# Second group's front moved ahead of the last accumulations, scores per token, and an end in halves

## The chip, the cores and the metric

One core of a Trainium2 chip runs the whole kernel in one launch. The metric is device time in microseconds, as the median of several executions; a profiled execution stands beside them. TensorE's clock has two levels, 1.2 and 2.4 GHz; the profile gives the granted clock as a share of 2.4.

## The reference

Three layers with residuals over x of 2048 tokens by 256: a feed-forward layer, an attention-like scan (Mamba-2), and the same feed-forward layer again with the same weights.

```python
x = x + 0.5 * ffn(layernorm(x), ...)
x = x + attn(layernorm(x), ...)
x = x + 0.5 * ffn(layernorm(x), ...)
# ffn: dense part and retrieved experts
queries = (h @ W_q).reshape(2, n, 64)
routing = einsum('tnd,tdk->tnk', queries, keys)      # 2 x 64 scores a token
scores2, idx2 = top_k(routing, 8)                    # then top 8 of the 8 x 8 sums
ew = silu(einsum('nh,nkh->nk', x, down_embed[indices])) * softmax(scores)
out = silu(x @ gate_w) * (x @ up_w) @ down_w + einsum('nk,nkh->nh', ew, up_embed[indices])
# attn: projection, causal convolution of 4 taps, silu, softplus(dt), chunked scan
# with decays exp(A dt), gate silu(z), RMS norm, output projection
```

The experts are computed densely: a weight per token and expert (512 of them, most of them zero) multiplies silu of the product with down_embed, and up_embed is accumulated over all.

## The kernel before

The five engines run programs of their own, written out by hand and tied by counting semaphores; what an engine does next is the order of its program. Each semaphore's count starts at a credit, so `nth(n)` is the n-th increment.

A feed-forward layer works in 4 blocks of 512 tokens (4 tiles of 128). A block has 12 units: 8 of the dense part (F, 128 of 1024 hidden columns each) and 4 of the experts (E, 128 of 512 each). `products(u)` on TensorE makes the unit's two products; ScalarE takes Silu of one, VectorE multiplies it by the other, ScalarE copies the high half (fp32r) of the result and POOL subtracts it to get the low half (`lo`); `accumulate(u - 2)` on TensorE then adds the unit into banks 4 and 5, as 12 matmuls (three combinations of halves for four tiles). After the last unit VectorE adds the banks into x (`finished`, line 614, one instruction a tile, semaphore `out`). The loop of a block is shifted by six units: units 0 to 5 of block i+1 run at the end of block i's body, so that the routing of block i+1 runs beside it.

Routing of a block: `raw_scores` (line 1456) multiplies keys by the block's queries, scores on partitions, into bank 6; ScalarE copies it to `rT` (line 969); `token_scores` (line 1461) transposes it by four tiles into bank 7; ScalarE copies that to `rtok` (line 973), and VectorE selects from there in ten parts (`routing`). The keys are f32 and a f32 matmul stands in the trace as two instructions; the weights and rows elsewhere are fp32r halves.

The scan works in 8 groups of two tiles (of 128 tokens). The front of a group is: normalized rows, four transposes (`transposed`, line 1535) into bank 0, high half by ScalarE (`hi_of`), low half by VectorE (`lo_of`, line 781), step sizes (`raw_dt`: on TensorE, 12 matmuls of 8 columns, then VectorE, line 819), five projections (`project`) with the convolution behind each, `softplus` in small VectorE steps (`sizes`), `step_sizes` (line 829), and POOL's `scan_in` (line 1295), which lays the step sizes on a diagonal for `decay_sums`. The tiles then run `tokens`, `within` (line 1602: 4 diagonal products of 128x128 and 8 heads), `from_before` and `to_after` (state in and out), `gate`, `gated_t`, `output`. A group's body holds the front of the next one.

The first group's front already runs beside the last block of the first feed-forward layer (`front_early`, `front_late`, after the units they name). The second group's front stands in `group(0, 0, True, False)`. Between the two, TensorE waits for `out` of all tiles (line 1669). There VectorE's order is: last product, `scan_in(1)` (line 789), `finished`, then in the group `weights_of(1, 0)` (line 791), `from_before(1)` (lines 803 and 809), `sums_of` for the last four tiles (line 475), `lo_of(1, 1)`, `scan_in(2)`, `raw_dt(1)` and the convolution. POOL's order is: last `lo`, `inputs(1)` (lines 1308 and 1312), `scan_in` of the second tile, `decayed(1)` (line 1318). The hand-written order on TensorE is:

```python
def group(b, q, front, prev):
    k, f, r = b * AG + 1, b + 1, 1 - q
    from_before(k, q, 0)
    if front:
        transposed(f)
    to_after(k)
    tokens(k + 1, b, q, 1)
    if front:
        raw_dt(f, r)
        project(f, r, 0)
    decay_sums(k + 1, 1)
    within(k, q, 0)
    gate(k + 1, q, 1)
```

At the end of the kernel ScalarE does, for the last unit, its Silu, then the high half of the unit before it, then its own; POOL subtracts both low halves; SyncE sends 4 tiles (512 KB) of x once four `out` are there (line 378).

## Time and profile before

| what | us |
|---|---|
| median of 3 executions | 744.42 (743.63 to 745.06) |
| the profiled execution: its own time | 745.32 |
| its span, first to last instruction | 743.4 |
| TensorE busy (matmul) | 663.7, 89% |
| VectorE busy | 576.1, 77% |
| ScalarE busy | 323.2, 43% |
| POOL busy | 298.8, 40% |

The mean granted clock is 0.971. The first feed-forward layer fills the span up to about 254 us, the scan to about 522, the second feed-forward layer the rest. The page names the engines PE (TensorE's matmuls), PEld (its weight loads), DVE (VectorE), ACT (ScalarE), POOL (GpSimd) and SP (SyncE). A row of the timeline gives start, duration, engine and line, and in brackets how long the engine stood idle ahead of it and who ended that. A row can hold several instructions (x12), merged.

### The profile page before, as it was taken

What the parts mean: (1) busy time and instruction counts of PE and PEld (TensorE: products, weight loads), DVE (VectorE), ACT (ScalarE), POOL (GpSimd) and SP (SyncE); (2) the same over time, 40 slices, a digit from 0 to 9 for tenths busy, and PEclk for the clock granted to TensorE, in tenths of its full rate; (3) what the DMA queues carried; (4) which work ended last, traced back from release to release, by engine and by line L of the source; (5) the groups of instructions that cost most, each with busy time, mean ns of one, the idle gap of its engine ahead of it and who ended that gap; (6) DMA issues with size and microseconds to landing.
All of it is one profiled execution on the core that took longest, in us unless ns stands there. A gap on an engine that the chain in (4) does not pass through costs nothing.

```text
span 743.4 us, 11945 instructions
## 1 busy us (share of the span) xinstructions
PE 663.7 (89%) x3728; PEld 535.0 (72%) x3728; DVE 576.1 (77%) x1421; ACT 323.2 (43%) x670; POOL 298.8 (40%) x214
## 2 busy tenths in 40 slices
PE   0678999999999988989898988989799999999996
PEld 0566788888889666757575756666587888888886
DVE  4999996897989567777696868775789995976941
ACT  3454423425335436454545556362453425334232
POOL 5255373455624514242323232332034542733632
PEclk9999999999999989999999999998999999999999
DMA  9101000000000000000000000000000000000000
GB/s 338 57 1 65 0 1 1 0 0 1 1 1 1 1 2 0 1 1 1 0 0 0 0 0 0 0 0 1 0 2 1 1 29 0 0 28 0 28 0 29
DMA packets 6275, 11.05 MB, mean 15 GB/s; under 512 B 736, under 2 KB 5088, under 8 KB 5856
## 3 DMA queue, kind: packets, MB, share of 16 engines
q1 hardware_dynamic: 6240, 10.62, 4.0%
q8 instruction: 18, 0.29, 0.2%
q14 instruction: 17, 0.14, 0.1%
HBM read 8.52 MB, written 2.10 MB: 14 GB/s over the span
## 4 chain that ended last, share of the span: by engine, by line
PE 40%; issue 25%; DVE 17%; POOL 13%; ACT 2%; SPq 1%; DVEq 1%; POOLq 0%; ACTq 0%
PE bank L1348 25%; PE bank L1483 10%; POOL workr L1221 3%; PE bank L1354 3%; POOL adiag L1300 3%; POOL work L1308 2%; POOL workr L1225 2%; POOL work L1233 2%; PE bank L1612 1%; POOL work L1312 1%; DVE equal L558 1%; DVE work L582 1%; DVE work L464 1%; DVE rs L416 1%; DVE equal L555 1%
## 5 line engine op out<-in xcount | busy, mean ns | idle before, releaser
L1221 POOL TENSOR_TENSOR workr<-work,workr 128x512 fp32r<-128x512 f32 x64 | 90.2, 1410 | 167.8 <-ACT workr L950 167.8
L1483 PEld LDWEIGHTS bank<-wd,workr 128*128 128x128 f32 x768 | 99.4, 190 | 10.3 <-DVE x L620 3.4
L1483 PE MATMUL bank<-wd,workr 128*128 128x256 f32 x768 | 103.3, 284 | 2.9 <-DVE x L620 1.5
L1348 PE MATMUL bank<-workr,wg 128*128 (+1 forms) x384 | 103.7, 405 | 1.4 <-DVE work L582 1.4
L1348 PE MATMUL bank<-workr,wu 128*128 (+1 forms) x384 | 98.3, 392 | 0.0
L950 ACT ACTIVATE workr<-work 128x512 fp32r<-128x512 f32 x64 | 40.4, 631 | 132.7 <-DVE work L582 116.7
L773 DVE SCALAR_TENSOR_TENSOR work<-work,small 128x256 f32<-128x256 f32 x120 | 82.7, 689 | 17.6 <-ACT hist L1101 15.8
L1354 PE MATMUL bank<-cst,work 128*128 128x128 f32 (+1 forms) x400 | 64.0, 284 | 33.6 <-DVE work L464 25.1
L1354 PEld LDWEIGHTS bank<-cst,work 128*128 128x128 f32 (+1 forms) x400 | 47.7, 146 | 62.4 <-issue 44.8
L1348 PEld LDWEIGHTS bank<-workr,wu 128*128 128x128 f32 x384 | 72.8, 190 | 15.6
L1348 PEld LDWEIGHTS bank<-workr,wg 128*128 128x128 f32 x384 | 69.3, 190 | 17.3 <-issue 3.9
L1348 PE MATMUL bank<-workr 128*128 128x256 f32 (+2 forms) x432 | 74.9, 317 | 6.8 <-DVE workr L783 4.8
L582 DVE SCALAR_TENSOR_TENSOR work<-work,bank 128x512 f32<-128x512 f32 x64 | 43.7, 683 | 40.4 <-PE bank L1348 22.4
L1348 PEld LDWEIGHTS bank<-workr 128*128 128x128 f32 x432 | 60.8, 200 | 12.4 <-DVE workr L783 6.1
L1225 POOL TENSOR_TENSOR workr<-work,workr 128x512 fp32r<-128x512 f32 x32 | 41.4, 1295 | 64.7 <-ACT workr L962 64.7
L1483 PEld LDWEIGHTS bank<-ue,workr 128*128 128x128 f32 x384 | 49.5, 191 | 9.4 <-POOL workr L1225 7.3
L1483 PE MATMUL bank<-ue,workr 128*128 128x256 f32 x384 | 52.0, 286 | 4.4 <-POOL workr L1225 4.4
L1233 POOL TENSOR_TENSOR work<-work 128x512 f32<-128x512 f32 x32 | 51.2, 1618 | 2.9 <-DVE work L537 2.4
L1348 PE MATMUL bank<-workr,de 128*128 (+1 forms) x192 | 52.3, 407 | 0.0
L1308 POOL TENSOR_TENSOR work<-work 128x512 f32<-128x512 f32 x16 | 21.4, 1338 | 74.8 <-ACT work L1128 74.8
L944 ACT ACTIVATE work<-bank 128x512 f32<-128x512 f32 x64 | 37.7, 589 | 19.6 <-PE bank L1348 19.3
L1318 POOL TENSOR_TENSOR state<-state,work 64x512 f32<-64x512 f32 x16 | 17.7, 1104 | 70.1 <-PE bank L1348 70.0
(147 smaller groups left out, 1200.9 us busy)
## 6 DMA issues: line engine op xcount, KB each, us to landing
x<-in_u SPq DMA_DIRECT2D x4, 512.0 KB, 6.8
out<-x SPq DMA_DIRECT2D x4, 512.0 KB, 3.0
work<-in_wu SPq DMA_DIRECT2D x1, 1024.0 KB, 5.8
work<-in_wg SPq DMA_DIRECT2D x1, 1024.0 KB, 7.8
work<-in_wd SPq DMA_DIRECT2D x1, 1024.0 KB, 11.8
work<-in_win SPq DMA_DIRECT2D x1, 640.0 KB, 3.6
work<-in_de SPq DMA_DIRECT2D x1, 512.0 KB, 11.0
work<-in_ue SPq DMA_DIRECT2D x1, 512.0 KB, 11.7
```

The lines of the kernel that those rows point to most:

```text
L582: v.scalar_tensor_tensor(gu[:, f % 2, :], TG[:, f % 2, :], 2.0, bank[pair("F", f) + 1][:, :], ALU.mult, ALU.mult)\
L773: w = v.scalar_tensor_tensor(dst, U[:, p % 2, k:k + AT], convw[:, c, k:k + 1], dst, ALU.mult, ALU.add)
L944: s.activation(TG[:, f % 2, :], bank[pair("F", f)][:, :], ACT.Silu).then_inc(S["tg"], 1)
L950: s.activation(gus[:, HI, f % 2, :], gu[:, f % 2, :], ACT.Copy).then_inc(S["guh"], 1)
L1221: gp.tensor_tensor(gus[:, LO, n % 2, :], gu[:, n % 2, :], gus[:, HI, n % 2, :].bitcast(fp32), ALU.subtract)\
L1225: gp.tensor_tensor(coefs[:, LO, n % 2, :], coef[:, n % 2, :], coefs[:, HI, n % 2, :].bitcast(fp32), ALU.subtract)\
L1233: gp.tensor_tensor(W[:, g, :].rearrange("p (x j) -> p x j", j=NKEY), ekey[:, g, 0:NKEY].unsqueeze(1).to_broadcast([P, XKEYS, NKEY]), exn[: ...
L1300: gp.tensor_tensor(adiag[g][:, :].rearrange("p (h l) -> p h l", h=NH), tri_incl.unsqueeze(1).to_broadcast([P, NH, P]), a[:, q, g, :].unsqu ...
L1308: gp.tensor_tensor(hb(xdt[:, g, :]), hb(xtok[:, :]), per_head(dt[:, q, g, :]), ALU.mult).then_inc(S["xdt"], 1)
L1348: last = nc.tensor.matmul(out, lhsT, rhs, start=n == 0, stop=n == len(pairs) - 1)
L1354: last = nc.tensor.transpose(o, t, ident[0:n, 0:n])
L1483: last = nc.tensor.matmul(o, lhsT, rhs, start=u % NU == 0 and m == 0 and g % 2 == 0, stop=u == NU - 1 and m == 2, skip_group_check=True)
```

## The change

- Scores per token: `raw_scores` is gone. `token_scores` multiplies each tile of queries by the keys directly, as four f32 matmuls with the queries as the stationary operand, into bank 7. For blocks after the first ScalarE first copies the block's queries to a tile of their own, `qblk`; in the first block TensorE reads them where they are. The tile `rT` and two semaphores go.
- The second group's front: its four transposes are issued ahead of the last accumulation of the first feed-forward layer, its `raw_dt` and first projection right behind that accumulation; `group(0, ...)` leaves them out. TensorE's wait for `out` of all tiles moves behind `within(1)`, which moves ahead of `from_before(1)`. ScalarE's `hi_of(1, 1)` moves ahead of the group, and its `sizes` and `conv_in` ahead of `tokens(2)`. VectorE does `weights_of(1, 0)` and `lo_of(1, 1)` ahead of `finished`, and `raw_dt(1)` ahead of `from_before(1)`. POOL does `scan_in` of the second tile ahead of `inputs(1)`.
- The end: in the last block of a layer ScalarE copies the third expert unit's high half before the Silu of the last. In the second layer the last low half is VectorE's, with a semaphore of its own; the last accumulation counts `ecol` at half and at the end, `finished` starts its first two tiles at the half, and SyncE sends the last four tiles in two parts.

The diff, cut to its core:

```diff
@@ -117,7 +117,7 @@
         gu = part("ffn", 2, BT)
-        rT = part("ffn", BT)
+        qblk = part("ffn", BT)
         rtok = part("ffn", GT, P)
@@ -228,9 +228,9 @@
         FFN_SEMS = {
-            "pe": ("hps", "qps", "rps", "rtps", "pps", "lps", "gps", "ups", "ecol", "gcol"),
-            "act": ("h", "q", "rT", "rtok", "exy", "tp", "tg", "guh", "coh"),
-            "dve": ("xn", "hl", "dxy", "exn", "w", "gu", "coef", "out"),
+            "pe": ("hps", "qps", "rtps", "pps", "lps", "gps", "ups", "ecol", "gcol"),
+            "act": ("h", "q", "qblk", "rtok", "exy", "tp", "tg", "guh", "coh"),
+            "dve": ("xn", "hl", "dxy", "exn", "w", "gu", "coef", "col_last", "out"),
             "pool": ("outer", "gul", "col")}
@@ -373,10 +373,13 @@
-            with sync.Fori(0, BLOCKS) as i:
+            with sync.Fori(0, BLOCKS - 1) as i:
                 sync.wait_ge(ffn_s[1]["out"], nth(i * GT + GT))
                 sync.dma_start(ov[:, ds(i * GT, GT), :], x[:, ds(i * GT, GT), :]).then_inc(out_sent, 16)
-            sync.wait_ge(out_sent, 16 * BLOCKS)
+            for t in (TILES - GT, TILES - GT // 2):
+                sync.wait_ge(ffn_s[1]["out"], nth(t + GT // 2))
+                sync.dma_start(ov[:, t:t + GT // 2, :], x[:, t:t + GT // 2, :]).then_inc(out_sent, 16)
+            sync.wait_ge(out_sent, 16 * (BLOCKS + 1))
@@ -609,14 +612,25 @@
                 if not more:
-                    finished(i, S, L)
-
-            def finished(i, S, L):
+                    if L == 1:
+                        lo_of_last(i, S)
+                    finished(i, S, L, L == 1)
+
+            def lo_of_last(i, S):
+
+                n = EC - 1
+                dve.wait_ge(S["coh"], nth(i * EC + EC))
+                v.tensor_tensor(coefs[:, LO, n % 2, :], coef[:, n % 2, :], coefs[:, HI, n % 2, :].bitcast(fp32), ALU.subtract)\
+                    .then_inc(S["col_last"], 1)
+
+            def finished(i, S, L, halves=False):
                 for g in range(GT):
...
                         dve.wait_ge(S["ecol"], nth(i * EC + EC))
+                    if halves and g == GT // 2:
+                        dve.wait_ge(S["ecol"], nth(i * EC + EC + 1))
                     v.scalar_tensor_tensor(x[:, t, :], bank[4 + g // 2][:, DM * (g % 2):DM * (g % 2 + 1)], 0.25, x[:, t, :],
@@ -659,6 +673,8 @@
                     scan_in(1)
+                    weights_of(1, 0)
+                    lo_of(1, 1)
@@ -865,21 +881,23 @@
                     norm()
-                weights_of(k, 0)
                 if prev:
+                    weights_of(k, 0)
                     norm()
                     from_before(k, b, q, 0, norm)
                 else:
+                    raw_dt(f)
                     from_before(k, b, q, 0)
...
                 norm()
-                if front:
+                if front and prev:
                     lo_of(f, r)
...
                 if front:
-                    raw_dt(f)
+                    if prev:
+                        raw_dt(f)
                     conv(f, r, 0, chains)
@@ -964,9 +982,8 @@
                 if part == 0:
-                    act.wait_ge(S["rps"], nth(i + 1))
                     act.wait_ge(S["rtps"], nth(i))
-                    s.activation(rT[:, :], bank[6][:, :], ACT.Copy).then_inc(S["rT"], 1)
+                    s.activation(qblk, qT[:, ds(i * BT, BT)], ACT.Copy).then_inc(S["qblk"], 1)
                 elif part == 1:
@@ -978,21 +995,23 @@
-            def step(u, i, S):
+            def step(u, i, S, last=False):
...
                     hidden_hi(before[2], S, before[1])
+                if last:
+                    experts_hi(before[2], S, before[1])
                 (hidden if kind == "F" else experts)(j, S, n)
-                if before and before[0] == "E":
+                if before and before[0] == "E" and not last:
                     experts_hi(before[2], S, before[1])
...
                 for u in range(START, NU + START * more):
-                    step(u, i, S)
+                    step(u, i, S, u == NU - 1 and not more)
                     if more:
@@ -1026,9 +1045,8 @@
                 step(0, 0, S)
-                scores(0, S, 0)
+                scores(0, S, 1)
                 step(1, 0, S)
-                scores(0, S, 1)
                 step(2, 0, S)
@@ -1157,12 +1175,17 @@
                 k, f, r = b * AG + 1, b + 1, 1 - q
-                if front:
+                if front and prev:
                     hi_of(f, r)
-                tokens(k + 1)
-                if front:
+                    tokens(k + 1)
                     sizes(f)
                     conv_in(f, r, 0)
+                elif front:
+                    sizes(f)
+                    conv_in(f, r, 0)
+                    tokens(k + 1)
+                else:
+                    tokens(k + 1)
                 exponents(k + 1, 1)
@@ -1200,6 +1223,7 @@
             tokens(1)
+            hi_of(1, 1)
             group(0, 0, True, False)
@@ -1242,7 +1266,7 @@
-            def ffn_block(i, S, more, first=False, late=(), front=None):
+            def ffn_block(i, S, more, first=False, late=(), front=None, last=False):
                 for u in range(NU):
@@ -1254,7 +1278,8 @@
                         outer(i + 1, S, (0, 1))
-                lo(NU - 1, i, S)
+                if more or not last:
+                    lo(NU - 1, i, S)
                 if more:
@@ -1275,7 +1300,7 @@
                         ffn_block(i, ffn_s[L], True)
-                    ffn_block(BLOCKS - 1, ffn_s[L], False)
+                    ffn_block(BLOCKS - 1, ffn_s[L], False, last=True)
@@ -1327,9 +1352,9 @@
             ffn(0)
-            inputs(1, 0, 0, 0)
             pool.wait_ge(ffn_s[0]["pps"], nth(BLOCKS * EC))
             scan_in(0, 0, (1,))
+            inputs(1, 0, 0, 0)
             group(0, 0, True, False)
@@ -1391,9 +1416,8 @@
                 pe.wait_ge(S["q"], nth(4))
-                raw_scores(0, S)
+                token_scores(0, S, True)
                 products(1, 0, S, True)
-                token_scores(0, S)
                 products(2, 0, S, True)
@@ -1423,7 +1447,7 @@
                 if u == NU + 2:
-                    pe.wait_ge(ffn_s[0]["rT"], nth(BLOCKS))
+                    pe.wait_ge(ffn_s[0]["hl"], nth(BLOCKS * KD))
                     transposed(0, True)
@@ -1452,26 +1476,35 @@
                     tokens(1, 0, 0, 0)
-
-            def raw_scores(i, S):
-
-                pe.wait_ge(S["rT"], nth(i))
-                mm(bank[6][:, :], [(keys[:, :], qT[:, ds(i * BT, BT)])]).then_inc(S["rps"], 1)
-
-            def token_scores(i, S):
-
-                pe.wait_ge(S["rT"], nth(i + 1))
+                    pe.wait_ge(att_s["lx"], nth(1))
+                    transposed(1)
+                elif u == NU + 1:
+                    raw_dt(1, 1)
+                    project(1, 1, 0)
+
+            def token_scores(i, S, first=False):
+
                 pe.wait_ge(S["rtok"], nth(i))
-                transposes([(cols(bank[7], g), cols(rT, g)) for g in range(GT)]).then_inc(S["rtps"], 1)
-
-            def accumulate(u, i, S):
+                if first:
+                    q = qT[:, 0:BT]
+                else:
+                    pe.wait_ge(S["qblk"], nth(i))
+                    q = qblk
+                for g in range(GT):
+                    last = mm(cols(bank[7], g), [(cols(q, g), keys[:, :])])
+                last.then_inc(S["rtps"], 1)
+
+            def accumulate(u, i, S, end=False):
...
                 else:
-                    pe.wait_ge(S["col"], nth(j * EC + (n + 1)))
+                    if end:
+                        pe.wait_ge(S["col_last"], nth(1))
+                    else:
+                        pe.wait_ge(S["col"], nth(j * EC + (n + 1)))
                     lhs, w, s = coefs, ue, S["ecol"]
@@ -1482,6 +1515,8 @@
                                                 stop=u == NU - 1 and m == 2, skip_group_check=True)
+                    if end and g == GT // 2 - 1:
+                        last.then_inc(s, 1)
                 last.then_inc(s, 1)
@@ -1511,8 +1546,6 @@
             def ffn_block(i, S, more, first=None):
-                if more:
-                    raw_scores(i + 1, S)
                 for u in range(START, NU + START * more):
@@ -1522,7 +1555,7 @@
                     for u in range(NU - LAG, NU):
-                        accumulate(u, i, S)
+                        accumulate(u, i, S, S is ffn_s[1] and u == NU - 1)
                         if first:
@@ -1626,16 +1659,20 @@
                 k, f, r = b * AG + 1, b + 1, 1 - q
+                if not prev:
+                    within(k, q, 0)
+                    pe.wait_ge(ffn_s[0]["out"], nth(TILES))
                 from_before(k, q, 0)
-                if front:
+                if front and prev:
                     transposed(f)
                 to_after(k)
                 tokens(k + 1, b, q, 1)
-                if front:
+                if front and prev:
                     raw_dt(f, r)
                     project(f, r, 0)
                 decay_sums(k + 1, 1)
-                within(k, q, 0)
+                if prev:
+                    within(k, q, 0)
                 gate(k + 1, q, 1)
@@ -1666,7 +1703,6 @@
             ffn(0)
-            pe.wait_ge(ffn_s[0]["out"], nth(TILES))
             pe.wait_ge(prep, PREPARED + 1)
```

## Rows read from the trace of the kernel before

**Rows 1.** Stretch, length; busy PE, PEld, DVE, ACT, POOL; clock, DMA share, GB/s
```profile
560.00:737.00 177.00, 173.09 (x1034) 151.18 (x1033) 132.73 (x266) 63.96 (x104) 83.11 (x58) 1.00 0.03 9
```
**Rows 2.** Timeline of TensorE, the head of a block and one step without scores
```profile
119.23 1.60 PE L1483 MATMUL bank<-wd,workr 128*128 128x256 f32 x12
...
124.64 1.67 PE L1483 MATMUL bank<-wd,workr 128*128 128x256 f32 x12
...
604.67 1.60 PE L1483 MATMUL bank<-wd,workr 128*128 128x256 f32 x12
...
608.85 1.60 PE L1483 MATMUL bank<-wd,workr 128*128 128x256 f32 x12
```
**Rows 3.** Timeline of TensorE, within() of the first scan group
```profile
278.36 1.05 PE L1609 MATMUL bank<-diagD,work 128*128 128x128 f32 x8
...
279.25 1.90 PE L1612 MATMUL bank<-work 128*128 128x64 f32 x16
```
**Rows 4.** Timeline of TensorE, waits in the first block of either layer
```profile
41.15 2.51 PE L1348 MATMUL bank<-workr,wg 128*128 128x512 f32 x6 [1.35 <-DVE work L582]
...
558.73 1.65 PE L1348 MATMUL bank<-workr,wq 128*128 128x512 f32 x6 [2.35 <-DVE workr L679]
```
**Rows 5.** Timeline of the hand-over, all engines
```profile
252.41 1.68 PE L1483 MATMUL bank<-ue,workr 128*128 128x256 f32 x12
...
252.73 1.05 POOL L1308 TENSOR_TENSOR work<-work 128x512 f32<-128x512 f32 x1 [2.00 <-ACT work L1128]
...
255.61 1.12 PE L1348 MATMUL bank<-state,work 64*128 64x512 f32 x2 [1.51 <-DVE x L620]
...
262.36 0.66 DVE L783 TENSOR_TENSOR workr<-bank,workr 128x512 fp32r<-128x512 f32 x1
...
263.07 3.80 PE L1348 MATMUL bank<-workr 128*128 128x8 f32 x18 [2.10 <-DVE workr L783]
...
280.39 0.17 DVE L829 TENSOR_TENSOR work<-work,negA 128x16 f32<-128x16 f32 x1
```
**Rows 6.** Durations of two lines, min, median and max in ns
```profile
L794 DVE TENSOR_TENSOR work<-work x16: 1217/1226/2360, 255.5 to 510.2; 128x1024 f32<-128x1024 f32 x16
...
L1318 POOL TENSOR_TENSOR state<-state,work x16: 1037/1040/1916, 256.8 to 514.7; 64x512 f32<-64x512 f32 x16
```
**Rows 7.** Busy time by stretch, the hand-over; columns as in rows 1
```profile
250.00:260.00 10.00, 8.49 (x42) 5.31 (x41) 4.82 (x8) 3.06 (x7) 6.59 (x5) 0.84 0.00 0
...
260.00:270.00 10.00, 7.90 (x29) 5.55 (x28) 6.07 (x32) 2.63 (x8) 2.09 (x2) 0.67 0.00 1
...
270.00:280.00 10.00, 10.00 (x67) 7.82 (x65) 7.56 (x28) 5.55 (x14) 1.04 (x1) 0.98 0.01 2
```
**Rows 8.** Timeline of the scan, four step-size exponents, and raw_dt with a projection
```profile
291.33 0.21 ACT L1155 ACTIVATE work<-bank 128x48 f32<-128x48 f32 x1
...
298.52 2.33 PE L1348 MATMUL bank<-workr 128*128 128x8 f32 x18 [0.46 <-DVE workr L783]
...
325.84 0.21 ACT L1155 ACTIVATE work<-bank 128x48 f32<-128x48 f32 x1
...
429.54 0.21 ACT L1155 ACTIVATE work<-bank 128x48 f32<-128x48 f32 x1
...
463.08 0.21 ACT L1155 ACTIVATE work<-bank 128x48 f32<-128x48 f32 x1
```
**Rows 9.** Timeline of the end, and busy time by stretch while the output leaves
```profile
729.30 1.59 PE L1483 MATMUL bank<-ue,workr 128*128 128x256 f32 x12
...
733.95 2.51 POOL L1225 TENSOR_TENSOR workr<-work,workr 128x512 fp32r<-128x512 f32 x2 [1.98 <-ACT workr L962]
...
734.25 0.63 ACT L962 ACTIVATE workr<-work 128x512 fp32r<-128x512 f32 x1 [0.37 <-PE bank L1483]
...
735.27 3.14 PE L1483 MATMUL bank<-ue,workr 128*128 128x256 f32 x24 [1.12 <-POOL workr L1225]
...
741.00:741.50 0.50, 0.00 (x0) 0.00 (x0) 0.00 (x0) 0.00 (x0) 0.00 (x0) 0.92 0.97 330
```

## The prediction

> **What bounds the kernel now.** I read the page first, then a table of busy time by stretches, then the timeline at four places: the head of a feed-forward block, the hand-over from the first feed-forward layer to the scan, one steady scan group, and the last 15 us. The page's first part shows TensorE as the busiest engine by far, and in the table the steady blocks of the second layer keep it busy for 173.1 of 177 us at full clock [rows 1]. So TensorE time taken out of a steady block is nearly all time gained. The profiled execution took 745.32 us for its span of 743.4; it lies 0.90 us above the median of the runs, 744.42. I take each difference from that execution and apply it to the median.
>
> Two places are bound otherwise. In the first block of each layer TensorE waits for VectorE, for 1.35 us before products(2) and for 2.35 us before the last query [rows 4]. In the hand-over TensorE stands 1.51 us for the sums of the last tiles and 2.10 us for the low half of the second group's rows, and works long stretches at 1.2 GHz [rows 5, 7].
>
> **Scores per token.** Per block the edit removes one f32 matmul of 512 columns (two instructions), four transposes and the wait between them, and adds four f32 matmuls of 128 columns (eight instructions). Head of a steady block now: from one accumulation (119.23) to the next (124.64) 5.41 us; the same step without scores, 604.67 to 608.85, takes 4.18 [rows 2]. So the scores cost 1.23 us, or 1.30 with the accumulation behind them, which is 0.07 longer. The nearest row to what comes in is the diagonal product of the scan, four f32 matmuls of 128x128 in eight instructions, 0.89 us to the next start, 1.05 busy [rows 3]. That saves 0.34 to 0.41; I take 0.36. If the last of the eight must drain and a seam of 0.2 is added, nothing is saved, so the ends are 0 and 0.41. Six blocks follow another block: 6 x 0.36 = 2.2 us (0 to 2.5). In the two first blocks I take 0, since VectorE sets both [rows 4]; if VectorE there were free, up to 0.8. ScalarE copies a block of queries from SBUF where it copied scores from PSUM, the same 128x512 elements, so its queue is as long as before; VectorE and POOL see only earlier scores.
>
> The Trainium skill speaks against this trade: "FP8 and Floating Point Precision", section TensorE Precision Notes, has true FP32 at four passes, and "TensorE: Matmul & The Clock Gate", Terms, has the transpose mode four times faster for FP32. By that the array streams 4 x 512 + 4 x 128 columns before and 4 x 4 x 128 after; an estimate from these pages is 512 columns less, 0.21 us a block and 1.3 us in six.
>
> **The hand-over.** In times of the trace of before. TensorE's last twelve accumulations start at 252.41 [rows 5]. Four transposes of the second group's rows now stand before them (0.4 us), so they end near 254.5. VectorE meanwhile runs scan_in(1), then weights_of(1,0), then lo_of(1,1), and only then the last tiles' sums. weights_of took 2.36 us there, beside a POOL instruction, and 1.22 as a rule [rows 6], so I bound it by these two. It will lie beside POOL's inputs(1), so I take it nearer the upper end; lo_of adds 0.7 [rows 5]. The low half is there between 254.8 and 255.9; I take 255.7. So TensorE stands 1.2 us, where it stood 1.51: the wait is renamed, not removed. The sums of the last tiles are queued behind it and end near 257.1, 1.5 us late. Their only reader is TensorE's from_before(1), which stands behind raw_dt, the first projection and within(1), so this costs nothing as long as these three take over 1.4 us.
>
> raw_dt and project take 2.33 us at full clock (eighteen instructions [rows 8]), 3.80 in the hand-over now [rows 5]. within takes 0.89 + 1.90 [rows 3], from_before 1.12 [rows 5]. So VectorE gets its yoff input at 255.7 + 2.3 + 2.8 + 1.1 = 261.9. It stands idle before that, about 4 us behind its raw_dt: a new wait. Then the state: POOL's decay of it takes 1.04 [rows 6], VectorE's sum of 128x512 or less some 0.7, so bn_stats begin at 263.7. From there VectorE runs on without stops. VectorE was busy 6.07 + 7.56 us between 260 and 280 [rows 7], of which 1.0 (lo_of, and raw_dt by my estimate 0.35) has moved forward, and some 0.3 lies behind 280; so 12.9 us of work carry it to the step sizes at 276.6, where it now arrives at 280.39 [rows 5]. That is 3.8 us earlier. TensorE is earlier by more (it no longer runs raw_dt, projection and gate behind each other there), so VectorE's queue sets the end of this group. POOL: the second adiag goes into the gap in which POOL waits for the tokens, 2.00 us [rows 5], about as long as the instruction, and no longer stands before the first state decay; I take nothing for it, 0.1 if it overhangs. ScalarE's hi_of(1,1) (0.6) falls in a gap.
>
> The clock decides what of the 3.8 is left. Over 250 to 260 it was 0.84 and over 260 to 270 0.67 [rows 7]: 3.2 and 6.6 us at 1.2 GHz, after TensorE had stood 1.51 and 2.10 us. The second wait is gone. The first is nearly as long as before, and what follows is raw_dt, whose moving operand is only eight wide, so I expect one fall of 3.2 us, in which TensorE loses half, 1.6. Hand-over: 3.8 - 1.6 = 2.2 us gained; ends 3.8 (no fall) and 0.5 (both falls stay, 3.2 + 6.6 halved, less what VectorE would cover).
>
> **The end.** ScalarE now copies the third expert chunk's high half before it looks for the last products. It waits only for the accumulation that starts at 729.30 and takes 1.59, so it starts near 731 and ends before 732. POOL's subtraction (two in 2.51 from 733.95, so 1.25 each) is then done by 733, not 735.2; TensorE's next accumulation starts where the former ends, 734.15, and not at 735.27 [rows 9]. The last high half is still copied at 734.25 to 734.88; VectorE subtracts it in 0.7 instead of POOL in 1.25: 735.65. So the last accumulation starts at 735.7. Before, it started 1.6 before the end of the pair (735.27 + 3.14), at 736.8 or, as the ends overlap, a little sooner: 1.0 us gained (0.6 to 1.1). The first two sums no longer wait for the second six matmuls, half of some 1.5: 0.7 gained (0.4 to 0.7). The output is then sent in two parts. SBUF to HBM moved 330 GB/s [rows 9], 512 KB in 1.5 us; half of it is on its way when the last sum is done: 0.7 gained, 0 if a second transfer costs as much again as it spares. Together 2.4 us (1.0 to 2.6). In the first layer the same reordering is hidden: decay_sums stands on TensorE before that accumulation; I take 0.
>
> **Sum.** 2.2 + 2.2 + 2.4 = 6.8. 744.42 - 6.8 = 737.6; the profiled execution by itself 738.5.
>
> **The rivals.**
> 1. No fall of the clock in the hand-over (the fall needs idle and thin work to meet). For it: the second wait is gone. Against it: 1.2 us idle and raw_dt stay. 1.6 more: 736.0. Chance 0.22.
> 2. Both falls stay, or VectorE's 4 us wait for from_before is longer. For it: narrow and 64-wide matmuls follow each other. Hand-over 0.5: 739.3. Chance 0.15.
> 3. Scores are a bad trade: the eight instructions cost near what they replace, 0 to 0.2 saved. For it: 1.05 busy and a seam of 0.2. Against it: the spacing of 0.89. It gives 738.2 to 739.8, middle 739.0. The skill's rule above is inside it. Chance 0.12.
> 4. The scan's period. Groups with a stretch of low clock take 34.51 us (291.33 to 325.84), the one without 33.54 (429.54 to 463.08) [rows 8]. Moved work can lay such stretches elsewhere: two more or two fewer are 1.9 us either way, 735.7 or 739.5. Chance 0.08.
> 5. Slower than before: the f32 weight loads of the scores are not hidden, each of the eight pays 0.19 for the load and 0.27 for the matmul, 3.7 us a block. That is 2.4 us more than the 1.30 removed, 14 us in six blocks, less 4.6 elsewhere: 754. It decides once the eight take over 2.1 us. Against it: 0.89 for eight of the same shape. Chance 0.02.
> The forecast as it stands has 0.41.
>
> **Numbers.** The ends of the unknown costs: lowest 744.42 - (2.5 + 3.8 + 2.6) = 735.5, with two slow stretches fewer 733.6; highest 744.42 - (0 + 0.5 + 1.0) = 742.9, all bad ends at once. I leave that corner and the lowest out: 734.0 to 741.3. A change below 0.2% (1.5 us) can't be told from none here; faster means below 742.9. Rival 5 gives slower 0.02; same needs nearly every bad end, 0.03; faster 0.95.
>
> **What would show it.** Scores: from accumulation to accumulation over a block's head near 5.05 us, not 5.41; no wait of ScalarE for scores' matmul. Hand-over: TensorE's wait for the low half near 1.2 us, its clock low once, the second group's step sizes some 2.2 us earlier than 280.39 after the gain of the three blocks before is taken off (so near 277). A VectorE idle of some 4 us in front of its yoff. End: TensorE waits at most 0.2 us before either of its last accumulations, VectorE subtracts, two transfers, last data 2.4 us nearer to the last products. I would be wrong if the low half came after 257, if the sums of the last tiles held from_before up, or if the scan's groups changed their length.

## The result, and the profile after

The changed kernel takes 738.96 us, the median of four runs (738.25 to 739.43), beside 744.23 us for the kernel before (four runs, 743.63 to 745.06). The ratio is 0.9931, with a 95% interval from 0.9916 to 0.9946: 5.3 us faster. The forecast was 737.6. Sixteen executions of the changed kernel in three series, later ones included, run from 734.25 to 739.43 with a median of 738.35.

The profiled execution took 739.43 for a span of 737.6; before it was 745.32 for 743.4. Of its page, the busy times and the granted clock in 40 slices:

```profile
PE 658.6 (89%) x3744; PEld 537.5 (73%) x3744; DVE 573.5 (78%) x1422; ACT 322.1 (44%) x668; POOL 298.4 (40%) x213
...
PEclk9997999999999989999999999998999999999999
```

Its stretches; the columns are those of [rows 1]:

```profile
50.00:60.00 10.00, 6.68 (x22) 5.22 (x21) 7.95 (x30) 5.86 (x10) 4.52 (x3) 0.68 0.00 0
...
250.00:260.00 10.00, 8.99 (x58) 7.55 (x58) 4.58 (x9) 4.83 (x10) 6.09 (x4) 0.92 0.00 0
260.00:270.00 10.00, 10.00 (x47) 6.59 (x45) 4.85 (x22) 2.79 (x8) 3.13 (x3) 0.91 0.00 1
270.00:280.00 10.00, 7.22 (x37) 5.58 (x37) 9.79 (x39) 5.59 (x15) 1.56 (x2) 0.83 0.01 2
...
330.00:340.00 10.00, 9.54 (x54) 7.13 (x53) 5.95 (x24) 4.62 (x10) 2.40 (x3) 0.83 0.01 2
...
400.00:410.00 10.00, 9.82 (x53) 7.55 (x54) 6.15 (x25) 4.02 (x10) 2.11 (x2) 0.83 0.00 0
...
470.00:480.00 10.00, 10.00 (x44) 6.19 (x42) 7.17 (x28) 5.28 (x12) 1.16 (x2) 0.83 0.00 0
...
555.00:731.00 176.00, 171.40 (x1032) 151.12 (x1033) 134.35 (x270) 63.45 (x103) 82.30 (x58) 1.00 0.03 9
```

The second layer is as full as it was [rows 1]. In the hand-over the two slices that had a clock of 0.84 and 0.67 [rows 7] now have 0.92 and 0.91, but the third fell from 0.98 to 0.83. The slice 50 to 60, in the first layer's first block, stands at 0.68: 1.2 GHz from 53.6 to 60.4. The new scores lie in that block too, so they are a suspect; the profiles of e_end and e_front below, which have the old scores, fall there as well (54.4 to 57.8, behind waits of 3.33 and 3.31 us).

The timeline after, TensorE at a block's head and in the first block, then the hand-over on all engines, and the end:

```profile
54.24 2.93 PE L1373 MATMUL bank<-workr,wq 128*128 128x512 f32 x6 [3.32 <-DVE workr L695]
...
249.22 0.69 DVE L594 SCALAR_TENSOR_TENSOR work<-work,bank 128x512 f32<-128x512 f32 x1 [0.56 <-ACT work L974]
...
254.29 1.05 POOL L1333 TENSOR_TENSOR work<-work 128x512 f32<-128x512 f32 x1 [0.36 <-ACT work L1146]
...
254.39 1.68 PE L1516 MATMUL bank<-ue,workr 128*128 128x256 f32 x12
...
254.41 2.01 DVE L810 TENSOR_TENSOR work<-work 128x1024 f32<-128x1024 f32 x1
...
255.41 1.91 POOL L1337 TENSOR_TENSOR work<-work 128x512 f32<-128x512 f32 x1
256.34 0.68 DVE L799 TENSOR_TENSOR workr<-bank,workr 128x512 fp32r<-128x512 f32 x1
256.94 1.40 DVE L634 SCALAR_TENSOR_TENSOR x<-bank,x 128x256 f32<-128x256 f32 x4
...
257.07 3.01 PE L1373 MATMUL bank<-workr 128*128 128x8 f32 x18 [1.00 <-DVE workr L799]
...
264.69 0.69 DVE L819 TENSOR_TENSOR work<-bank,work 128x512 f32<-128x512 f32 x1 [5.61 <-PE bank L1373]
...
274.85 0.66 PE L1379 MATMUL bank<-cst,work 128*128 128x128 f32 x4 [2.78 <-DVE work L833]
...
279.27 0.17 DVE L845 TENSOR_TENSOR work<-work,negA 128x16 f32<-128x16 f32 x1
...
659.36 1.59 PE L1516 MATMUL bank<-wd,workr 128*128 128x256 f32 x12
...
663.54 1.05 PE L1373 MATMUL bank<-keys,work 128*128 128x128 f32 x8
664.35 1.68 PE L1516 MATMUL bank<-wd,workr 128*128 128x256 f32 x12
...
729.41 4.79 PE L1516 MATMUL bank<-ue,workr 128*128 128x256 f32 x36
...
731.77 0.69 DVE L623 TENSOR_TENSOR workr<-work,workr 128x512 fp32r<-128x512 f32 x1 [0.84 <-ACT workr L980]
...
733.53 1.47 DVE L634 SCALAR_TENSOR_TENSOR x<-bank,x 128x256 f32<-128x256 f32 x4 [1.07 <-PE bank L1516]
734.31 1.11 SPq L381 DMA_DIRECT2D out<-x  x2
```

Read it in three pieces. The head of a block takes 664.35 - 659.36 = 4.99 us, where it took 5.41 [rows 2]. At the end the three last accumulations follow each other without a gap (36 matmuls in 4.79), where [rows 9] had a wait of 1.12; VectorE does the last subtraction and its four sums begin before TensorE has ended. In the hand-over TensorE stands 1.00 for the low half instead of 1.51 and 2.10 [rows 5], and the second group's step sizes stand at 279.27, not 280.39. Not in the forecast is the wait of 2.78 at 274.85, for VectorE's gated product.

To see where the time goes I cut each profile at the same VectorE instructions, which never change place in its order: the first gated product, the ninth (late in the first block), the last of the layer (249.22 above), the second group's step sizes (279.27), the first variance of the scan, its last, then the same three of the second layer, and the end of the span. All in us, worked out from their starts:

| | first block, layer 1 | to its last product | to step sizes | to first variance | scan | into layer 2 | first block | to its last product | end |
|---|---|---|---|---|---|---|---|---|---|
| before | 44.39 | 162.87 | 32.73 | 12.11 | 229.80 | 14.56 | 42.61 | 153.92 | 10.01 |
| after | 46.37 | 162.19 | 30.05 | 13.04 | 228.11 | 14.58 | 42.15 | 153.09 | 7.36 |

So -2.65 at the end, -1.29 in the second layer, -2.68 up to the step sizes of which 0.93 is given back at once, -1.69 in the scan, -0.68 in the first layer's later blocks, and +1.98 in its first block; the first gated product itself starts 0.26 later. The scan's 1.69 goes with two groups fewer with a stretch of low clock: after has three (the slices at 330, 400 and 470), before had five, beside one in the last group that both have. Two of those of before that have no partner after:

```profile
300.00:310.00 10.00, 10.00 (x45) 6.38 (x44) 7.35 (x26) 5.09 (x12) 1.27 (x2) 0.83 0.01 2
...
370.00:380.00 10.00, 10.00 (x47) 6.26 (x46) 7.40 (x26) 5.21 (x12) 1.14 (x2) 0.86 0.00 0
```

### The profile page after: what moved, and what is told of

It reads as the page before. It is cut to its first block, busy times and chain, and to the rows that moved or that the text cites. A ratio compares the mean times of both kernels' runs of the same rounds, so it can differ in the third digit from the quotient of the medians.

```text
span 737.6 us, 11962 instructions
## 1 busy us (share of the span) xinstructions
PE 658.6 (89%) x3744; PEld 537.5 (73%) x3744; DVE 573.5 (78%) x1422; ACT 322.1 (44%) x668; POOL 298.4 (40%) x213
## 4 chain that ended last, share of the span: by engine, by line
PE 40%; issue 26%; DVE 17%; POOL 13%; ACT 2%; SPq 1%; DVEq 1%; POOLq 0%; ACTq 0%
PE bank L1373 25%; PE bank L1516 11%; POOL workr L1245 3%; POOL adiag L1325 3%; PE bank L1379 2%; POOL work L1333 2%; POOL workr L1249 2%; POOL work L1257 2%; POOL work L1337 1%; DVE work L467 1%; PE bank L1645 1%; DVE rs L421 1%; DVE work L585 1%; DVE work L773 1%; DVE workr L695 1%
## 5 line engine op out<-in xcount | busy, mean ns | idle before, releaser
L1373 PE MATMUL bank<-workr,wg 128*128 (+1 forms) x384 | 102.2, 402 | 3.0 <-DVE work L585 3.0
L968 ACT ACTIVATE workr<-work 128x512 fp32r<-128x512 f32 x64 | 40.4, 632 | 139.3 <-DVE work L585 123.3
L1379 PE MATMUL bank<-cst,work 128*128 128x128 f32 (+1 forms) x368 | 58.8, 284 | 35.8 <-DVE work L467 25.0
L1379 PEld LDWEIGHTS bank<-cst,work 128*128 128x128 f32 (+1 forms) x368 | 43.2, 145 | 62.3 <-issue 42.2
L1325 POOL TENSOR_TENSOR adiag<-cst,work 128x1024 f32<-128x1024 f32 x16 | 32.2, 2028 | 37.8 <-DVE work L845 37.8
## 6 DMA issues: line engine op xcount, KB each, us to landing
work<-in_wd SPq DMA_DIRECT2D x1, 1024.0 KB, 12.7
```

Source lines behind the costliest of these rows:

```text
L968: s.activation(gus[:, HI, f % 2, :], gu[:, f % 2, :], ACT.Copy).then_inc(S["guh"], 1)
L1325: gp.tensor_tensor(adiag[g][:, :].rearrange("p (h l) -> p h l", h=NH), tri_incl.unsqueeze(1).to_broadcast([P, NH, P]), a[:, q, g, :].unsqu ...
L1373: last = nc.tensor.matmul(out, lhsT, rhs, start=n == 0, stop=n == len(pairs) - 1)
L1379: last = nc.tensor.transpose(o, t, ident[0:n, 0:n])
```

## The experiments

The theory under test is the forecast's: three independent gains of 2.2, 2.2 and 2.4 us, of which the second is limited by one fall of the clock that thin work behind a wait brings. The rival is that the hand-over gained nothing lasting, since a later wait or a fall elsewhere takes it back, and that the rest of the gain is scores and end. Each ratio is to runs of the kernel before on the same chip and in the same series; these had medians of 743.94, 743.84 and 743.89 us.

**One part alone, and the changed kernel again.** e_scores is the kernel before with the scores per token alone:

```diff
-                transposes([(cols(bank[7], g), cols(rT, g)) for g in range(GT)]).then_inc(S["rtps"], 1)
+                for g in range(GT):
+                    last = mm(cols(bank[7], g), [(cols(q, g), keys[:, :])])
+                last.then_inc(S["rtps"], 1)
```

> The kernel before with the scores per token alone. Theory (the edit is worth its price at the head of a block, and lengthens one idle time in the first block): each of the four heads that TensorE bounds takes 0.4 us less, 1.6 in all; if the longer idle of TensorE in the first block of the first layer (3.3 us where it was 1.7) brings the clock down there at every execution, 2.2 us are lost, and the kernel is 0 to 1 us slower than before. Rival (that fall was chance): no low clock between 53 and 61 us, and the kernel is 1.6 to 2.1 us faster than before.

Measured: 741.61 us (739.38 to 745.29, ten runs), ratio 0.9966 [0.994, 0.9991]. Its head of a block on TensorE:

```profile
660.44 1.60 PE L1481 MATMUL bank<-wd,workr 128*128 128x256 f32 x12
...
664.62 1.05 PE L1346 MATMUL bank<-keys,work 128*128 128x128 f32 x8
665.43 1.68 PE L1481 MATMUL bank<-wd,workr 128*128 128x256 f32 x12
```

Again 4.99 us, and the eight instructions take 0.81 to the next start. Its cuts read 162.10, 42.16 and 153.06 where before has 162.87, 42.61 and 153.92: 0.77 + 0.45 + 0.86 = 2.1 us. The gain of the scores is shown. The clock did not do what either side of the expectation says: in this profile it is low from 54.7 to 58.1, and the first block takes 45.27 us, 0.88 more than before, yet the kernel is 2.3 us faster by its median.

e_front is the kernel before with the hand-over alone:

```diff
+                elif u == NU + 1:
+                    raw_dt(1, 1)
+                    project(1, 1, 0)
```

> The kernel before with the second group's front moved alone. Theory: the second group's step sizes come 2 to 3 us earlier relative to the last expert product of the first layer, with one stretch of low clock behind raw_dt; the whole is 1.5 to 3 us faster. Rival (the gain seen in the scan is due to where low-clock stretches happened to lie): this kernel has five groups with such a stretch as before, and less than 1 us is gained.

Measured: 743.3 us (740.48 to 744.46, ten runs), ratio 0.9983 [0.9961, 1.0005]: no difference that ten runs can show. Its profile, timeline of TensorE and the slice:

```profile
256.84 2.32 PE L1358 MATMUL bank<-workr 128*128 128x8 f32 x18 [1.00 <-DVE workr L785]
...
260.45 3.51 PE L1627 MATMUL bank<-work 128*128 128x64 f32 x16
```

```profile
260.00:270.00 10.00, 10.00 (x32) 6.18 (x31) 2.69 (x7) 0.69 (x3) 1.42 (x2) 0.53 0.00 1
```

raw_dt runs at full clock behind its wait of 1.00, and the clock then falls under the 64-wide matmuls, which take 3.51 instead of 1.90 [rows 3], and is 0.53 over the whole slice. In that execution the order of the change gained nothing: 32.79 us to the step sizes, 32.73 before. The rival has its gain right (0.6 us) and its reason wrong: this profile has three such groups in the scan, not five.

e_end is the kernel before with the end alone:

```diff
+                if last:
+                    experts_hi(before[2], S, before[1])
                 (hidden if kind == "F" else experts)(j, S, n)
```

> The kernel before with the end alone. Theory: 2.65 us faster, as read from the two traces between the last expert product's accumulation and the end of the span (10.84 against 8.19), and the rest of the trace is as before within 0.1 us if the clock's falls are tied to the program. Rival (falls are chance): other parts of the trace differ by 1 us or more from the kernel before though their program is the same.

Measured: 741.83 us (741.5 to 743.88, ten runs), ratio 0.9985 [0.9966, 1.0003]; the last cut of its profile is 7.44, not 10.01. The interval of the ratio still holds 1, but the cut is 7.36 to 7.45 in every profile that has the end in halves, and 9.97 to 10.01 in those without. The rest of its profile speaks for the rival: 45.14 in the first block beside 44.39 and 31.33 to the step sizes beside 32.73, in parts that the edit leaves alone. A place that the trace resolves to 0.1 us is better judged there than by the whole time.

e_again is the changed kernel once more, in the same series.

> The changed kernel once more, unchanged, for a second profile. Theory (low-clock stretches are set by the program): low clock again at 53 to 61 us, at 67 to 71, and in three scan groups, time 738.3 to 739.4. Rival (chance of the execution): the stretches lie elsewhere, and their number in the scan differs.

Measured: 735.77 us (734.25 to 739.23, six runs), ratio 0.9904 [0.987, 0.9938]. The three parts alone give 2.3 + 0.6 + 2.1 = 5.0 us by their medians; the whole gives 8.2 here and 5.3 in the first comparison. Its hand-over, TensorE and VectorE, and the slice:

```profile
254.93 2.32 PE L1373 MATMUL bank<-workr 128*128 128x8 f32 x18 [1.00 <-DVE workr L799]
...
271.12 0.66 PE L1379 MATMUL bank<-cst,work 128*128 128x128 f32 x4 [2.77 <-DVE work L833]
```

```profile
260.96 0.69 DVE L819 TENSOR_TENSOR work<-bank,work 128x512 f32<-128x512 f32 x1 [4.04 <-PE bank L1373]
...
275.38 0.17 DVE L845 TENSOR_TENSOR work<-work,negA 128x16 f32<-128x16 f32 x1
```

```profile
260.00:270.00 10.00, 8.35 (x25) 3.36 (x24) 8.58 (x34) 4.60 (x9) 4.20 (x4) 1.00 0.01 2
```

Same program, same waits of 1.00 and 2.77 us, and no fall at all: 28.30 us to the step sizes. It had a long one at 40.6 to 47.4 instead, in the first block. So where the clock falls differs between executions of one kernel. The spans of the two profiles lie 5.1 us apart, and 4.7 of it are in three cuts: the first block (44.34 beside 46.37), the step sizes and the cut behind them.

**Without the hand-over.** e_nofront is the changed kernel with the hand-over of before (scores and end stay):

```diff
-                elif u == NU + 1:
-                    raw_dt(1, 1)
-                    project(1, 1, 0)
```

> The changed kernel with its hand-over put back: scores and end stay. Theory (the three parts add up, and chance of the clock is the rest): from the last expert product of the first layer to the second group's step sizes 31.3 to 32.8 us, as in the three profiles without the move, where the changed kernel shows 28.3 to 30.1; time 739.0 to 740.0, so 1.5 to 3 us slower than the changed kernel. Rival (the move gives nothing, as its run alone at 0.9983 of before may say): the same time as the changed kernel within 0.7 us.

Measured: 739.6 us (736.84 to 740.62, four runs), ratio 0.9945 [0.9926, 0.9964]; 31.69 us to the step sizes. Its median is 1.25 above the 738.35 of the changed kernel, and the intervals overlap. Over profiles: four without the move have 32.73, 31.74, 31.33 and 31.69, mean 31.87; six with it have 30.05, 28.30, 32.79, 30.18, 29.90 and 28.29, mean 29.92. That is 1.95 gained up to the step sizes, with a 95% interval from 0.2 to 3.7 by the scatter of these ten. The next cut is 12.10 to 12.11 in the four; in the six it is 12.09 and 12.10 in two, and 12.89 to 13.22 in four, so that a mean of 0.65 goes back: 1.3 net. By the same scatter the net gain lies between -0.4 and 3.0, so that it is earlier at the step sizes is shown, and that something lasts is not. The rival stands for this order; the next versions bear on it.

**Mending what was late.** In the changed kernel VectorE stands idle for 4 to 5.6 us before its yoff (its multiplication of from_before's product) and then works almost without a stop, so e_sums lets it take the norm work of the next tiles into that idle stretch:

```diff
                     raw_dt(f)
-                    from_before(k, b, q, 0)
                     sums_of(TILES - GT, GT, ffn_s[0]["out"])
                     ch.wait()
+                    norm()
+                    from_before(k, b, q, 0)
```

> The changed kernel with VectorE's bn_stats of the last tiles and their aggregation ahead of from_before(1), where VectorE stands idle for 5.6 us. Theory (VectorE's queue, not TensorE, sets the end of this group): its 2.0 us leave the path, the second group's step sizes come 1.5 to 2.0 us earlier at equal clock (26.3 to 28.3 after the last expert product), 1 to 2 us faster in all. Rival (TensorE sets it): the step sizes stay at 28.3 or more, and the time stays that of the changed kernel.

Measured: 737.06 us (734.28 to 739.86, five runs), ratio 0.9909 [0.9878, 0.994]; 28.01 to the step sizes, but 13.23 behind them. Not to be told from the changed kernel by its time. The expected 1.5 to 2.0 us at equal clock are not there: the changed order has 28.30 in e_again and 28.29 in f_whole, where the clock held behind raw_dt as it did here, so 0.3 is gained. VectorE's idle time before yoff did fall, from 4.04 to 2.02, but its work behind now lies beside POOL's two instructions of 1.04 (begun 264.08) and 1.11 (265.20):

```profile
264.08 1.32 DVE L789 SCALAR_TENSOR_TENSOR work<-work,small 128x256 f32<-128x256 f32 x1
...
265.32 1.02 DVE L763 TENSOR_SCALAR work<-work 128x16 f32<-128x16 f32 x1
```

In e_again the same two take 0.84 and 0.16. That is 1.3 of the 2.0 us that were moved.

e_both also lets VectorE make the low half before weights_of:

```diff
                     scan_in(1)
-                    weights_of(1, 0)
                     lo_of(1, 1)
+                    weights_of(1, 0)
```

> As the one with the sums ahead, and besides lo_of(1,1) ahead of weights_of(1,0) on VectorE. Theory: TensorE's wait for the low half (1.0 us) goes, raw_dt starts 1.0 us sooner, and with it everything up to from_before(1); 0.5 to 1.0 us less than with the sums alone, and fewer falls of the clock behind it. Rival (weights_of now comes too late for within(1)): TensorE waits there for weights_of instead, nothing is gained.

Measured: 733.33 us (732.34 to 736.52, four runs), ratio 0.987 [0.9845, 0.9896]. f_both is the same kernel on another chip:

> The version with both reorderings on VectorE once more, beside the changed kernel. Theory: TensorE goes through the hand-over without a stop, so the clock seldom falls there, and the version is 2 to 4 us faster than the changed kernel, near 734. Rival (733.33 was luck with the clock): within 1 us of the changed kernel.

Measured: 732.54 us (728.92 to 737.17, six runs), ratio 0.9864 [0.9837, 0.9891]. Its timeline, TensorE and then VectorE:

```profile
252.92 1.68 PE L1517 MATMUL bank<-ue,workr 128*128 128x256 f32 x12
254.57 2.33 PE L1374 MATMUL bank<-workr 128*128 128x8 f32 x18
256.74 1.05 PE L1643 MATMUL bank<-diagD,work 128*128 128x128 f32 x8
...
270.46 0.66 PE L1380 MATMUL bank<-cst,work 128*128 128x128 f32 x4 [2.46 <-DVE work L833]
```

```profile
253.83 0.69 DVE L799 TENSOR_TENSOR workr<-bank,workr 128x512 fp32r<-128x512 f32 x1 [0.93 <-ACT workr L1107]
254.44 1.63 DVE L810 TENSOR_TENSOR work<-work 128x1024 f32<-128x1024 f32 x1
...
260.61 0.69 DVE L819 TENSOR_TENSOR work<-bank,work 128x512 f32<-128x512 f32 x1 [0.91 <-PE bank L1374]
...
274.72 0.17 DVE L845 TENSOR_TENSOR work<-work,negA 128x16 f32<-128x16 f32 x1
```

TensorE passes from the last accumulation to raw_dt without standing, VectorE's idle stretch before yoff has shrunk from 4.04 to 0.91, and the step sizes come after 26.97 us (27.44 in e_both). The intervals of both series lie below that of the changed kernel of the last series (0.9933 [0.9914, 0.9951], f_after below): this version beats both kernels. The interval of e_again (0.987 to 0.9938) is wide enough to overlap, but eight of the ten executions of this version are below all sixteen of the changed kernel. From the last product to the first variance it takes 40.2 and 39.1 us, the changed kernel 43.1, 40.4 and 43.1. Between f_both and e_again, the two with no fall of the clock there, lie 1.3 us: so much is the order's, and the rest of the distance is falls that did not come. The scan's cut is shorter too, 226.49 and 222.98 instead of 227.8 to 228.4; in f_both the last group, slice 500 to 510, has a clock of 1.00, where f_after has 0.66. Whether that follows from where the first group begins or is the chance of two executions stays open.

f_lo has the second edit alone, without that of e_sums:

> The changed kernel with lo_of(1,1) ahead of weights_of(1,0) alone. Theory (TensorE's 1.0 us wait and the thin raw_dt behind it bring the clock down; with the wait gone it mostly holds): step sizes 27.3 to 28.5 us after the last expert product, 1 to 3 us faster than the changed kernel. Rival (the sums' place is what pays in the version with both): as the changed kernel.

Measured: 736.32 us (734.07 to 737.14, four runs), ratio 0.9906 [0.9881, 0.993]; 28.00 to the step sizes and 13.48 behind them. Its four executions lie below all six of the changed kernel on the same chip (f_after, 738.16 to 739.25), by 2.3 us in the medians and as its theory has it, but not below those of e_again. So the low half's place pays in this series; the sums' place alone can't be told from the changed kernel, and the two together beat it by far more than the noise. With e_sums TensorE still stands 1.00 for the low half; with f_lo it doesn't, but VectorE is idle for 2.93 before its yoff.

f_after is the changed kernel in the last series:

> The changed kernel unchanged, for more executions beside the next two kernels. Theory (its time scatters with where the clock falls, 734.3 to 739.4 so far): a median between 736 and 738.5, a ratio of 0.990 to 0.993. Rival (the two medians so far, 738.96 and 735.77, are two kinds of chip): a median near one of them with a spread under 1 us.

Measured: 738.66 us (738.16 to 739.25, six runs), ratio 0.9933 [0.9914, 0.9951]: the first comparison again. That lies just outside the expected 736 to 738.5, and with a spread of 1.1 us near the rival: that chips differ in what they make of this kernel is not excluded. The six of e_again, on one chip too, spread from 734.25 to 739.23.

**The first block.** The profile after lost 1.98 us there. e_fill computes the up product of unit 3 twice in the first layer's first block, six matmuls of repeated work just before the wait of 3.32; no part of the computation is left out.

```diff
-                products(3, 0, S, True)
+                products(3, 0, S, True, L == 0)
```

> The changed kernel with six matmuls more in the first block of the first layer: one product of unit 3 is computed twice, in a stretch where TensorE waits 1.7 to 3.3 us for VectorE anyway. Theory (TensorE's idle time there decides whether the clock falls behind it, and the fall costs up to 2.2 us as the products behind it are on the path): the low stretch between 53 and 61 us is gone or harmless, the first block ends at 84.8 to 85.0 as in the shortest profile, mean time 0 to 1 us less. Rival (the fall has nothing to do with idle time): low clock there all the same, and the time not changed.

Measured: 736.71 us (734.55 to 737.36, four runs), ratio 0.9892 [0.9871, 0.9913]. TensorE there, and the slice:

```profile
54.14 1.67 PE L1373 MATMUL bank<-workr,wq 128*128 128x512 f32 x6 [0.43 <-DVE workr L695]
```

```profile
50.00:60.00 10.00, 9.57 (x55) 8.20 (x54) 9.14 (x31) 6.22 (x10) 4.94 (x3) 1.00 0.00 0
```

The wait is 0.43, the clock stays at 1.00 in this slice, and six matmuls of 512 columns that took 2.93 take 1.67. The first block is 44.41 us, not 46.37. But the changed kernel itself has 44.34 in e_again and 44.74 in f_after, with the fall elsewhere, and e_again has a wait of 0.44 there without the repeated work. An earlier fall shortens this wait: it is 3.3 where the clock held up to it, 1.7 behind a short fall at 42 (before, f_after), 0.44 behind e_again's long one. e_fill too has a short fall, at 41.2 to 44.6. So one profile doesn't show that the filling is what kept the clock up; by the time it can't be told from the changed kernel. What it does show is that six matmuls more cost nothing there, since TensorE stood there for VectorE.

**The end in one piece.** f_whole is the changed kernel with its new order of the low halves but one count, four sums and one transfer for the last four tiles:

```diff
-            for t in (TILES - GT, TILES - GT // 2):
-                sync.wait_ge(ffn_s[1]["out"], nth(t + GT // 2))
...
-                    finished(i, S, L, L == 1)
+                    finished(i, S, L)
```

> The changed kernel with the last tiles in one piece: the last accumulation counts once, the four sums start together, one transfer of 512 KB. Theory (halves give 0.7 us at the sums and 0.7 at the transfer, the low halves' order 1.0 to 1.2): from the last expert product to the end of the span 8.7 to 8.9 us, where the changed kernel shows 7.4 and the kernel before 10.0. Rival (a second transfer costs what it spares): 8.1 or less.

Measured: one run, 735.61 us, which says nothing on 2 us. The timeline at its end, for a span of 733.8:

```profile
724.05 4.79 PE L1513 MATMUL bank<-ue,workr 128*128 128x256 f32 x36
...
728.88 1.42 DVE L631 SCALAR_TENSOR_TENSOR x<-bank,x 128x256 f32<-128x256 f32 x4 [1.78 <-PE bank L1513]
730.49 0.38 SPq L378 DMA_DIRECT2D out<-x  x1
```

From the end of the last matmul to the end of the span it takes 733.8 - 728.84 = 5.0 us, as before (743.4 - 738.41, [rows 9]); with halves 737.6 - 734.20 = 3.4. The last cut is 10.01 before, 8.92 here and 7.36 to 7.45 with halves: 1.1 for the order, 1.5 for the halves. The trace divides the halves further: the sums end 0.8 us behind TensorE instead of 1.5, and the span ends 2.6 us behind the sums instead of 3.5.

## Why the forecast came out, and which steps of it missed

**The sum.** 738.96 lies 1.4 above the 737.6 and inside the range from 734.0 to 741.3. The parts are 2.1 to 2.3 for the scores (forecast 2.2), 2.6 for the end (2.4), and for the hand-over 1.3 net (2.2), of which even the sign is not shown by itself: 6.1 instead of 6.8. The term that was too large is the hand-over's. The rest of the distance is inside the scatter that the clock brings: the median of another series of the same kernel was 735.77.

**Scores.** The head of 4.99 against a forecast of 5.05 confirms the price per block, 0.42, just beyond the good end of the bounds, as the eight instructions take 0.81 to the next start and not the 0.89 of the nearest row; rival 3 (a bad trade) falls, and rival 5 (weight loads not hidden) too. The Trainium skill's "FP8 and Floating Point Precision", section TensorE Precision Notes, with four passes for true FP32, gave an estimate of 0.21 us a block; the measured 0.42 is twice that, and the measurement decides. TensorE had no wait between the old product and its transposes, though the forecast lists one among what goes:

```profile
120.66 1.02 PE L1348 MATMUL bank<-work,keys 128*128 x2
...
124.28 0.60 PE L1354 MATMUL bank<-cst,work 128*128 128x128 f32 x4
```

The four transposes cost 0.36 us to the next start at 124.64, where the estimate has 0.21 for them; that is the larger part of the difference. The step that missed is the placing: six heads at 0.36, and nothing for the layers' own first scores. The heads for blocks 2 and 3 give some 0.4 each in either layer. The head for block 1 gives nothing: in the second layer it too takes 4.99 instead of 5.41, but the wait for VectorE's product behind it grows from 0.56 to 0.98 (before and e_scores). And the second layer's own first scores, which I had at 0 since VectorE holds TensorE at a later point [rows 4], give 0.45 ahead of that point, between the fourth and the fifth gated product. Two heads too many, one gain overlooked and a price 0.06 too low: that 2.1 met 2.2 is luck in part. One sum of it is off besides: rival 3's 0 to 0.2 saved a block give 738.6 to 739.8, not 738.2.

**Hand-over.** Borne out: the wait renamed, 1.00 us for the low half (forecast 1.2, and in e_both it is gone once the low half goes first); VectorE's idle stretch before yoff, 4.04 where the clock held (forecast 4); the sums of the last tiles late without harm; and the gain up to the step sizes, 1.95 on the mean of the profiles beside 2.2. Without a fall the gain is 31.87 - 28.30 = 3.6 (forecast 3.8), with a long one, as in e_front, none. So the forecast's case of one fall, rival 1 (none) and rival 2 (both stay) all happen, in different executions of one order: it was wrong to treat them as alternatives of which the kernel picks one. In before's times the low half ends at 255.5 (forecast 255.7), and from bn_stats to the step sizes VectorE takes 12.7 us in e_again (12.9). The step that missed is where the count stops: "VectorE's queue sets the end of this group" was followed only as far as the step sizes, and TensorE was put down as earlier by more, with nothing for what its standing costs. With more moved ahead, TensorE runs out of work behind its second from_before and stands 2.46 to 2.78 us for the gated product (L833 on VectorE), which no row of before showed. In four of six profiles with the move a further fall of the clock begins just behind that wait, and 0.8 to 1.1 us go back before the scan's first variance. In e_again, e_front and f_both a wait of 2.46 to 2.77 there brings no fall, and nothing goes back.

One price inside it can be read to the tenth. VectorE's weights_of takes 2.01 us in the hand-over, as in the forecast's upper half, and 1.22 elsewhere: POOL's instruction had begun at 254.29, VectorE's at 254.41; POOL ends at 255.34, VectorE 1.08 later, and POOL's next, begun at 255.41, takes 1.91 instead of 1.05. Each waits for the other in turn. The Trainium skill's "SBUF — State Buffer", section Who interferes with whom, has it so for a VectorE instruction with two SBUF inputs beside a GpSimd one that reads SBUF; the trace agrees. Putting the instruction for which TensorE waits (the low half) ahead of that collision is what f_lo and e_both do.

**End.** 1.1 for the order (forecast 1.0), and for the halves 0.7 at the sums and 0.9 at the transfer (0.7 and 0.7). The order and the halves are shown by f_whole against the profiles with and without halves; the division of the halves is read from the trace, as no run has one without the other.

**Scan.** The 1.69 us that the profile after gained there were not claimed, and rightly so: they are two slow stretches fewer. Rival 4 priced them (1.9 for two), but as a thing that the moved work may cause; with the hand-over as before, this cut is 229.80 in one profile and 227.85 in another (e_nofront), so a difference of 1.9 comes without any moved work.

**What is not shown.** Why the clock falls in one execution and not in the next of the same program. All that rows show is where: the falls looked at here came behind a wait of TensorE or under narrow matmuls, and at only a part of the places where such work stands.

## What to carry to other kernels

When work is moved ahead of a hand-over, follow each engine until the queues meet again, not only to the first instruction that gets earlier: the wait comes back where the moved engine runs dry, here 15 us later. Order what a waiting engine needs ahead of a long instruction that another engine holds up, and give the engine that now idles something that lies on its later path, with an eye on what that work will then lie beside; the sums' place alone was lost in the noise, the low half's alone gave 2.3 us in one series, and the two together gave some 0.7%. And judge a change of 2 us in 740 at its own place in the trace, over several profiles, since whole times of one kernel spread by 5 to 7 us.

## What the hardware did that I had not expected

The granted clock of one kernel falls at other places in each execution. First block of the first layer: 0.68 over 50 to 60 us in the profile after, 1.00 in the same slice of e_again, whose program is identical; hand-over 260 to 270 us: 0.91 and 1.00. What a fall costs depends on where it lies: at 40 to 47 us, even a long one as in e_again leaves the first block at 44.3 to 44.7; a short one that begins at 54 goes with 44.9 to 45.3, and the one of 6.8 us from 53.6 with 46.4. Nor is a fall free of the ones before it: the wait at 54 us is 3.3 us long where the clock held until then and 0.44 behind the long early fall, as TensorE then has its work left to do while VectorE goes on. The time of the kernel before spreads from 740.87 to 747.97 over fifty executions, though its first four lay within 1.5 us.

Sending the last 512 KB in two transfers rather than one, each behind its own sums, ended the span 1.6 us earlier after the last matmul (3.4 against 5.0), 0.9 of it behind the last sum: a second transfer's own cost did not show.

Moving VectorE's work does not keep its price: two instructions of 0.84 and 0.16 us took 1.32 and 1.02 beside POOL's in e_sums.
